# First convolution of a two-layer MetaFormer: a ring of four transposed strips and a new order of the step

## The chip, the cores and the metric

The kernel runs on one core of one Trainium2 chip. The metric is the device time of one execution in microseconds (us). The profile is one execution taken by the hardware profiler; its times are counted from the start of its span.

## The reference, cut to what matters

Two layers, each a convolution-like mixer and then a mixture of experts. Only the first mixer is touched by the change. It computes, for every pixel of a 4 x 128 x 128 image with 128 channels, an attention over its 3 x 3 neighbourhood and adds the nine results back to the neighbours:

```python
K, HEADS, C, K2 = 3, 4, 128, 9
att = einsum('bhwc,oc->bhwo', x, w_qkv)              # 81 logits for each of 4 heads
att = softmax(att.reshape(B, N, HEADS, K2, K2) * scale, axis=-1)
v = einsum('pij,bnpj->bnpi', w_v, patches)           # nine shifted copies of x, each with its own matrix
out = einsum('bhnpq,bhnqd->bhnpd', att, v)
for p, (di, dj) in enumerate(3 x 3):                 # added back at the shifted place
    acc[:, :, di:di + H, dj:dj + W] += out[:, :, p]
return einsum('bhwc,oc->bhwo', acc[..., 1:H + 1, 1:W + 1], w_proj)
```

In the kernel a layer norm precedes it and a residual sum follows it. All of it is in f32.

## The kernel before, in words

`conv0_phase` is the first of four phases and works on strips of eight image rows, one strip a step, 68 steps: 64 strips and four to fill and empty the pipeline. The steps are a software pipeline written out by hand: in step s the strip s is normalised and transposed, strip s-1 gets its logits and softmax, and strip s-2 its values and sums. The loop (`Fori`) has two steps in its body, u = 0 and 1, so that buffers can alternate; each engine runs this loop on its own instruction stream, and semaphores alone order the engines. A step has four quarters k of 32 columns, each with four parts i.

- **TensorE**: for each (k, i), `logits` of one row in the first two quarters (L499), a `fill` (L517; 18 in a step, the values of the pixels, into one of two banks) and `accumulate(k, i)` (L537, and L545 for the ninth neighbour at the end of a quarter), which multiplies values by bands of attention weights of the quarter before. `project(k - 2)` (L564) stands at (2, 0) and (3, 0). `turn_x(0)` and `turn_x(1)` (L556) transpose the two halves of the normalised strip, at (3, 3) and at the end of the step. The transposed strip lies in `xT[u]`, one of two sets of buffers, while the fills of the same step read the old contents of `xT[u]` (strip s-2) and the logits read `xT[old]` (strip s-1).
- **ScalarE**: copies each fill out of its bank (`keep_fill`, L430), each quarter's sums into Y (`keep_acc`, L466, after the first fill of the next quarter), takes the exponentials (`exps`, L436), normalises the strip (`normal`, L442) and copies the transposes in three forms, shifted by a row each (`keep_x`, L452), after all fills of the step.
- **VectorE**: reads the logits (`logit_row`: maximum L314, difference L315), row statistics (L344, L350), the softmax sums (`norms`, L322 to L328), the bands (`bands(k)`, two halves of four tiles by `make_band`, L223, and `ninth_bands`), joins overlapping columns and rows of the sums (`join_cols` L306, `join_rows` L359) and adds the residual (`add_z`, L337). Its order is written out: join_cols(-2), logits row 0, statistics, row 1, moments, rows 2 and 3, bands(0), join_cols(-1), join_rows, rows 4 and 5, norms(0), rows 6 and 7, ninth_bands, bands(1), shift, join_cols(0), norms(1), bands(2), add_z(0), join_cols(1), bands(3), add_z(1).
- **GpSimd**: rstd by a power (L252), and after the first half of the transposes is copied it copies the edge rows between neighbouring strips (L254, L256); the next step's fills wait for that.
- **SyncE**: in order, the load of the next strip, the residual's load, the attention of a strip out to HBM in two parts (L204), its reload in band form as A (L210) and A8 (L213) for the next step, and the store of the result (L216).

TensorE's `project(g)` waits for `z_added`, so project(1) waits for VectorE's add_z(0); `logits(r)` waits for VectorE to have read row r-2; `accumulate(k, 0)` waits for both halves of its bands and for `join_cols` of the sums that lay in its bank:

```python
if i == 0:
    pe.wait_ge(acc_kept, s * 4 + k)
    pe.wait_ge(band_d, (s * 4 + k) * 2)
    pe.wait_ge(v_kept, s * NF + fills_before(k) + 2)
```

Of the kernel before, what the change touches and what calls it, by code (L numbers as in the profile page):

```python
# [7 lines left out]
ALU = mybir.AluOpType  # L8
# [22 lines left out]
BAND = 63  # L31
REGION = (SROWS + 2) * (QCOLS + 2)
# [43 lines left out]
def conv0_phase(nc, xp, wqkvT, wvT, wprojT, x1):  # L76
# [7 lines left out]
    with ExitStack() as ctx:  # L84
# [24 lines left out]
        xT = [[sb(f"xT{i}_{di}", [128, W + 2, SROWS]) for di in range(K)] for i in range(2)]  # L109
# [69 lines left out]
        def _(sp):  # L179
# [10 lines left out]
            with sp.Fori(0, STEPS0 // 2, 1) as it:  # L190
                for u in range(2):
# [36 lines left out]
        def _(pool):  # L228
# [17 lines left out]
            with pool.Fori(0, STEPS0 // 2, 1) as it:  # L246
                for u in range(2):
# [6 lines left out]
                    pool.tensor_tensor(xT[old][2][:, 1:W + 1, SROWS - 1], xT[u][1][:, 1:W + 1, 0],  # L254
                                       keep[:, bass.ds(s, 1)].to_broadcast((128, W)), ALU.mult)
                    pool.tensor_tensor(xT[u][0][:, 1:W + 1, 0], xT[old][1][:, 1:W + 1, SROWS - 1],  # L256
# [3 lines left out]
        def _(dve):  # L260
            for buf in (*xT[0], *xT[1], A[0], A8[0], V[1], V8, Y[0], Y[1], mask, band[1], acc_ps[1], band8):
                last = dve.memset(buf[:], 0.0)
# [21 lines left out]
            with dve.Fori(0, STEPS0 // 2, 1) as it:  # L284
                for u in range(2):
# [78 lines left out]
                    def bands(k):  # L364

                        dve.wait_ge(A_loaded[u][k], (it + u) * 64)
                        dve.wait_ge(acc_made, s * 4 + k)
                        for half in range(2):
                            js = slice(4 * half, 4 * half + 4)
                            make_band(dve, band[k % 2][:, js].rearrange("p j g h l -> p (j g h) l"),  # L370
                                      A[u][:, QTILES * k + 4 * half:QTILES * k + 4 * half + 4].rearrange("p j g x -> p (j g x)"),
                                      QTILES).then_inc(band_d, 1)
# [9 lines left out]
                    join_cols(-2)  # L382
# [3 lines left out]
                    moments_of()  # L386
                    logit_row(2)
                    logit_row(3)
                    bands(0)
                    join_cols(-1)  # L390
                    join_rows()
                    logit_row(4)
                    logit_row(5)
                    norms(0)
                    logit_row(6)
                    logit_row(7)
                    ninth_bands()
                    bands(1)
                    dve.wait_ge(rstd_ready, s + 1)
                    dve.scalar_tensor_tensor(shift[:], moments[:, :, 0], -1.0, rstd[:], ALU.mult, ALU.mult).then_inc(shift_ready, 1)  # L400
                    join_cols(0)
                    norms(1)
                    bands(2)
                    add_z(0)
                    join_cols(1)
                    bands(3)
# [4 lines left out]
        def _(act):  # L411
# [3 lines left out]
            with act.Fori(0, STEPS0 // 2, 1) as it:  # L415
                for u in range(2):
# [29 lines left out]
                    def keep_x(g):  # L446

                        act.wait_ge(xT_turned, s * 2 + g + 1)
                        for di in (1, 0, 2):

                            first, end = max(4 * g, di - 1), min(4 * g + 4, SROWS + di - 1)
                            last = act.activation(xT[u][di][:, 1:W + 1, first + 1 - di:end + 1 - di],  # L452
                                                  turn_ps[:].rearrange("c (w r) -> c w r", r=4)[:, :, first - 4 * g:end - 4 * g], ACT.Copy)
# [14 lines left out]
                    for f, (k, i) in enumerate(FILLS):  # L468
                        keep_fill(f)
                        if i == 0:  # L470
                            keep_acc(k - 2)
                        if (k, i) == (1, 4):
# [3 lines left out]
                        if (k, i) in ((2, 2), (2, 3), (3, 0), (3, 1)):  # L476
                            r = 2 * ((2, 2), (2, 3), (3, 0), (3, 1)).index((k, i))
                            normal(r)
                            normal(r + 1)
                    keep_x(0)  # L480
                    keep_x(1)

        @block.tensor
        def _(pe):
# [3 lines left out]
            with pe.Fori(0, STEPS0 // 2, 1) as it:  # L488
                for u in range(2):
# [1213 lines left out]
```

## Time and profile before

| | us |
|---|---|
| median of three runs | 9682.26 |
| lowest, highest | 9656.12, 9692.58 |
| the profiled execution | 9646.93 |
| its span in the profile | 9645.2 |
| first convolution: first and last edge copy of GpSimd | 88.29, 3755.60 |

The profile gives, for each instruction, start, length, engine and line, and the idle time of its engine just before with what ended it. "PE" is TensorE's matmuls, "PEld" its weight loads, "DVE" VectorE, "ACT" ScalarE, "POOL" GpSimd, "SPq" SyncE's queue. "issue" as a releaser means that the engine waited for nothing that the profile shows. Each f32 matmul of the code stands as two in the counts.

### The profile page before, as it was taken

Reading aid. Unit: us, or ns where it says so; the run is one execution under the profiler, and the core shown is the slowest. Engines: PE = TensorE matmul, PEld = TensorE weight load, DVE = VectorE, ACT = ScalarE, POOL = GpSimd, SP = SyncE. Lnnn points to the kernel's source line nnn. Section 1 sums busy time; section 2 is a strip of 40 time slices with the busy share of each in tenths; the row PEclk is TensorE's granted clock in tenths of the full one; section 3 lists DMA queues with packets and bytes.
Section 4 is the critical chain, followed back from the end, with each engine's and each line's share of the span. In section 5 each row is a group of like instructions: output and inputs, shape, how many; then the busy total and the mean of one; then the engine's idle time right before and its main releaser. Section 6 shows DMA issues by size and latency. Waiting matters only on the chain. (4 is left out here: it accounts for less than half of the span.)

```text
span 9645.2 us, 369222 instructions
## 1 busy us (share of the span) xinstructions
PE 7623.2 (79%) x141914; PEld 5789.9 (60%) x141914; DVE 6363.2 (66%) x22160; ACT 4891.8 (51%) x15052; POOL 2840.0 (29%) x2469
## 2 busy tenths in 40 slices
PE   6777777777777776639398989999898979896658
PEld 5666666666666664229266656666566656663248
DVE  7777777777767777980366656666566656667951
ACT  3333334333333333320187867877687868784310
POOL 0000000000000001220265655555565646563221
PEclk9889889888989897555599989999899989996555
DMA  2333323333333332233011111111111111112232
GB/s 73 82 79 79 86 76 85 79 78 86 78 82 80 79 85 77 81 83 105 20 28 29 28 28 27 25 32 26 28 31 27 30 31 28 29 29 58 81 92 74
DMA packets 1115468, 562.47 MB, mean 58 GB/s; under 512 B 455664, under 2 KB 1077812, under 8 KB 1113840
## 3 DMA queue, kind: packets, MB, share of 16 engines
q1 hardware_dynamic: 1109744, 535.27, 21.8%
q8 instruction: 1183, 19.38, 0.8%
q0 software_dynamic: 4096, 4.17, 0.2%
q14 instruction: 445, 3.65, 0.1%
HBM read 375.83 MB, written 162.33 MB: 56 GB/s over the span
## 5 line engine op out<-in xcount | busy, mean ns | idle before, releaser
L1330 POOL TENSOR_TENSOR c_prob<-c_prob,c_inv 128x784 f32<-128x784 f32 x1024 | 1528.3, 1492 | 1493.5 <-DVE c_inv L1445 1493.5
L1527 ACT ACTIVATE c_prob<-c_score,c_low 128x196 f32<-128x196 f32 x4096 | 1815.6, 454 | 89.4 <-DVE c_low L1385 89.4
L430 ACT ACTIVATE c_V<-c_v_ps 128x512 f32<-128x512 f32 x1224 | 732.4, 598 | 2039.7 <-PE c_v_ps L517 2034.5
L517 PE MATMUL c_v_ps<-c_wv,c_xT 128*32 128x128 f32 x39168 | 1474.5, 292 | 110.8 <-issue 109.9
L517 PEld LDWEIGHTS c_v_ps<-c_wv,c_xT 128*32 128x32 f32 x39168 | 1197.4, 118 | 377.7 <-issue 262.7
L223 DVE TENSOR_TENSOR c_band<-c_A,c_mask 128x2016 f32<-128x2016 f32 x612 | 1349.4, 2252 | 0.0
L1567 PE MATMUL c_probT_ps<-c_ident,c_prob 128*98 128x128 f32 x8192 | 1137.5, 283 | 0.0
L537 PE MATMUL c_acc_ps<-c_band,c_V 128*32 128x60 f32 x34816 | 759.6, 229 | 412.2 <-DVE c_band L223 360.0
L1567 PEld LDWEIGHTS c_probT_ps<-c_ident,c_prob 128*98 128x98 f32 x8192 | 873.5, 130 | 239.4 <-issue 211.0
L537 PEld LDWEIGHTS c_acc_ps<-c_band,c_V 128*32 128x32 f32 x34816 | 655.8, 118 | 501.7 <-DVE c_band L223 264.8
L1445 DVE RECIPROCAL c_inv<-c_total 128x4 f32<-128x4 f32 x1024 | 179.7, 176 | 1160.6 <-ACT c_prob L1527 630.7
L1515 ACT ACTIVATE c_probT<-c_probT_ps 98x512 f32<-98x512 f32 x1024 | 613.1, 599 | 586.0 <-PE c_probT_ps L1567 586.0
L1385 DVE CUSTOM_DVE_ANT_0 c_score<-c_score_ps,c_bias_in 128x196 f32<-128x196 f32 x3072 | 906.4, 351 | 2.0 <-issue 2.0
L254 POOL TENSOR_TENSOR c_xT<-c_xT,c_keep 128x128 f32<-128x128 f32 x68 | 31.8, 468 | 2819.4 <-ACT c_xT L452 2819.4
L1527 ACT ACTIVATION_READ_ACCUMULATOR c_prob<-c_score,c_low 128x1 f32 x4096 | 813.2, 199 | 0.0
L1556 PE MATMUL c_score_ps<-c_kwin,c_q_pair 32*128 32x196 f32 x8192 | 649.9, 387 | 107.5 <-DVE c_low L1385 92.7
L1463 DVE COPY c_probT<-c_probT_ps 98x512 f32<-98x512 f32 x1024 | 701.4, 685 | 30.3 <-PE c_probT_ps L1567 29.8
L1625 PE MATMUL c_both_ps<-c_probT,c_value 128*32 128x128 f32 x16384 | 669.1, 282 | 1.4 <-ACT c_attT L1541 1.4
L1612 PE MATMUL c_both_ps<-c_wv,c_xwin 128*98 128x128 f32 x4096 | 654.0, 284 | 12.2 <-ACT c_attT L1541 12.2
L499 PE MATMUL c_logit_ps<-c_wrot,c_xT 128*32 128x324 f32 x4352 | 476.4, 507 | 205.8 <-issue 117.2
L1556 PEld LDWEIGHTS c_score_ps<-c_kwin,c_q_pair 32*128 32x128 f32 x8192 | 329.5, 188 | 488.0 <-issue 317.1
L1612 PEld LDWEIGHTS c_both_ps<-c_wv,c_xwin 128*98 128x98 f32 x4096 | 510.1, 169 | 67.1 <-issue 19.7
(203 smaller groups left out, 12448.1 us busy)
## 6 DMA issues: line engine op xcount, KB each, us to landing
att_hbm<-c_att SPq DMA_DIRECT2D x136, 648.0 KB
c_A<-att_hbm SPq DMA_DIRECT2D x1088, 72.0 KB, 2.3
c_xs<-x SPq DMA_DIRECT2D x72, 512.0 KB, 4.5
c_xin<-xp SPq DMA_DIRECT2D x69, 512.0 KB, 5.6
c_xres<-xp SPq DMA_DIRECT2D x68, 512.0 KB
x<-c_xout SPq DMA_DIRECT2D x68, 512.0 KB
f_xg<-x SPq DMA_DIRECT2D x68, 512.0 KB, 4.2
f_xg<-out SPq DMA_DIRECT2D x68, 512.0 KB, 4.1
```

Of the source, the lines that this page charges most:

```text
L223: return dve.tensor_tensor(out.rearrange("p j (r s) -> p j r s", s=K2), bcast(src.rearrange("p (j s) -> p j s", s=K2), 2, BAND // K2), bca ...
L430: act.activation(dst.rearrange("p j c -> p (j c)"), v_ps[f % 2][:], ACT.Copy).then_inc(v_kept, 1)
L517: last = pe.matmul(v_ps[f % 2][32 * p:32 * p + 32, C * t:C * t + C], xT[u][di][:, 4 * j + dj:4 * j + dj + 4, :].rearrange("c w r -> c (w r ...
L537: pe.matmul(place_of[32 * h:32 * h + 32, :, 4 * j:4 * j + 6], V[(k - 1) % 2][:, g, j, 32 * h:32 * h + 32], band[(k - 1) % 2][:, j, g, h, 0 ...
L1330: pool.tensor_tensor(prob[m % 4][:], prob[m % 4][:], bcast(inv[m % 4][:], 2, NKEY), ALU.mult).then_inc(prob_ready, 1)
L1385: last = dve.tensor_tensor_reduce(score[i % 2][:, p, :], score_ps[p][:, 0:NKEY], bias_of(i)[:, p].rearrange("q k r -> q (k r)"), 1.0, MASK ...
L1463: dve.tensor_copy(probT[m % 2][0:KHALF, 2:4].rearrange("k p h q -> k (p h q)"), probT_ps[1][0:KHALF, :]).then_inc(probT_kept_d, 1)
L1527: last = act.activation(prob[m % 4][:, p, :], score[m % 2][:, p, :], ACT.Exp, bias=low[m % 4][:, p:p + 1], scale=-1.0, accum_out=total[m % ...
L1556: last = pe.matmul(score_ps[p][:, 0:NKEY], q_pair[u % 2][32 * p:32 * p + 32, bc].rearrange("c h q -> c (h q)"), kwin[u % SLOTS][32 * p:32 ...
L1567: last = pe.transpose(probT_ps[half][0:KHALF, at:at + 128], prob[m % 4][:, p, KHALF * k:KHALF * k + KHALF], ident[:])
L1612: last = pe.matmul(value_ps[0:KHALF, C * k:C * k + C], xwin[v % SLOTS][:, BS * vc + WIN // 2 * k:BS * vc + WIN // 2 * (k + 1), :].rearrang ...
L1625: last = pe.matmul(att_ps[32 * p:32 * p + 32, :], value[m % 2][:, k, 32 * p:32 * p + 32], probT[m % 2][:, p, k, :], start=(k == 0), stop=( ...
```

## The change

`xT` gets four sets of buffers (RING = 4) and every engine's loop body four steps, so that step s writes `xT[slot]` while fills read `xT[slot - 2]` and logits `xT[slot - 1]`. The transposes move from (3, 3) and the end of the step to (3, 0) and (3, 2), ahead of that part's accumulation; ScalarE copies them after the fills (3, 1) and (3, 3) and normalises one fill earlier. ScalarE copies a quarter's sums ahead of the first fill of the next quarter, not behind it. VectorE makes bands in halves that stand apart, between logits rows, and TensorE's accumulation starts on the first half and asks for the second at i = 2; join_cols(-2) moves behind the moments, shift behind bands(0), ninth_bands and join_cols(-1) with join_rows ahead of row 5. VectorE clears six more buffers at the start.

```diff
+RING = 4
-        xT = [[sb(f"xT{i}_{di}", [128, W + 2, SROWS]) for di in range(K)] for i in range(2)]
+        xT = [[sb(f"xT{i}_{di}", [128, W + 2, SROWS]) for di in range(K)] for i in range(RING)]
...
-            with sp.Fori(0, STEPS0 // 2, 1) as it:
-                for u in range(2):
+            with sp.Fori(0, STEPS0 // RING, 1) as turn:
+                for slot in range(RING):
+                    it, u = turn * (RING // 2) + slot // 2, slot % 2
...
-            for buf in (*xT[0], *xT[1], A[0], A8[0], V[1], V8, Y[0], Y[1], mask, band[1], acc_ps[1], band8):
+            for buf in (*xT[0], *xT[1], *xT[2], *xT[3], A[0], A8[0], V[1], V8, Y[0], Y[1], mask, band[1], acc_ps[1], band8):
...
-                    def bands(k):
-                        dve.wait_ge(A_loaded[u][k], (it + u) * 64)
-                        dve.wait_ge(acc_made, s * 4 + k)
-                        for half in range(2):
+                    def bands(k, half):
+                        if half == 0:
+                            dve.wait_ge(A_loaded[u][k], (it + u) * 64)
+                            dve.wait_ge(acc_made, s * 4 + k)
...
-                    join_cols(-2)
                     logit_row(0)
                     statistics()
                     logit_row(1)
                     moments_of()
+                    join_cols(-2)
                     logit_row(2)
+                    bands(0, 0)
                     logit_row(3)
-                    bands(0)
+                    bands(0, 1)
+                    dve.wait_ge(rstd_ready, s + 1)
+                    dve.scalar_tensor_tensor(shift[:], moments[:, :, 0], -1.0, rstd[:], ALU.mult, ALU.mult).then_inc(shift_ready, 1)
+                    logit_row(4)
+                    ninth_bands()
                     join_cols(-1)
                     join_rows()
-                    logit_row(4)
                     logit_row(5)
                     norms(0)
                     logit_row(6)
+                    bands(1, 0)
                     logit_row(7)
-                    ninth_bands()
-                    bands(1)
-                    dve.wait_ge(rstd_ready, s + 1)
-                    dve.scalar_tensor_tensor(shift[:], moments[:, :, 0], -1.0, rstd[:], ALU.mult, ALU.mult).then_inc(shift_ready, 1)
+                    bands(1, 1)
                     join_cols(0)
                     norms(1)
-                    bands(2)
+                    bands(2, 0)
+                    bands(2, 1)
                     add_z(0)
                     join_cols(1)
-                    bands(3)
+                    bands(3, 0)
+                    bands(3, 1)
                     add_z(1)
...
-                            last = act.activation(xT[u][di][:, 1:W + 1, first + 1 - di:end + 1 - di],
+                            last = act.activation(xT[slot][di][:, 1:W + 1, first + 1 - di:end + 1 - di],
...
                     for f, (k, i) in enumerate(FILLS):
-                        keep_fill(f)
                         if i == 0:
                             keep_acc(k - 2)
+                        keep_fill(f)
...
-                        if (k, i) in ((2, 2), (2, 3), (3, 0), (3, 1)):
+                        if (k, i) in ((2, 1), (2, 2), (2, 3), (3, 0)):
...
-                    keep_x(0)
-                    keep_x(1)
+                        if (k, i) in ((3, 1), (3, 3)):
+                            keep_x(i // 2)
...
-                                             xT[old][1][:, 1 + g:1 + W:4, r],
+                                             xT[slot - 1][1][:, 1 + g:1 + W:4, r],
...
-                                                 xT[u][di][:, 4 * j + dj:4 * j + dj + 4, :].rearrange("c w r -> c (w r)"), wv_sb[:, q, :],
+                                                 xT[slot - 2][di][:, 4 * j + dj:4 * j + dj + 4, :].rearrange("c w r -> c (w r)"), wv_sb[:, q, :],
...
                             pe.wait_ge(acc_kept, s * 4 + k)
+                            pe.wait_ge(band_d, (s * 4 + k) * 2 - (1 if k else 0))
+                            pe.wait_ge(v_kept, s * NF + fills_before(k) + 2)
+                        if i == 2:
                             pe.wait_ge(band_d, (s * 4 + k) * 2)
-                            pe.wait_ge(v_kept, s * NF + fills_before(k) + 2)
...
-                            if (k, i) == (3, 3):
-                                turn_x(0)
+                            if (k, i) in ((3, 0), (3, 2)):
+                                turn_x(i // 2)
                             accumulate(k, i)
...
-                    turn_x(1)
```

GpSimd's edge copies take `xT[slot - 1]` and `xT[slot]` for `xT[old]` and `xT[u]`.

## Rows read from the trace of the kernel before

**Rows 1.** Timeline, GpSimd: start, length, engine, line, operation, idle before and releaser.

```profile
88.29 0.47 POOL L254 TENSOR_TENSOR c_xT<-c_xT,c_keep 128x128 f32<-128x128 f32 x1 [40.14 <-ACT c_xT L452]
...
3755.60 0.47 POOL L254 TENSOR_TENSOR c_xT<-c_xT,c_keep 128x128 f32<-128x128 f32 x1 [41.08 <-ACT c_xT L452]
```

**Rows 2.** Busy time per stretch: even and odd step; each engine, clock, DMA, GB/s.

```profile
2001.38:2062.70 61.32, 45.74 (x1433) 38.23 (x1433) 40.20 (x62) 21.71 (x39) 2.52 (x3) 0.81 0.31 76
2062.70:2113.57 50.87, 41.44 (x1436) 34.67 (x1432) 40.40 (x62) 20.50 (x38) 2.54 (x4) 0.93 0.34 85
```

**Rows 3.** Table of waits, VectorE, 1000 to 3600 us: total, times, longest.

```profile
DVE c_Y L306 <- ACT c_Y L466: 522.1, 86, 14.5
```

**Rows 4.** Timeline of the odd step from its first logits.

```profile
2063.24 0.82 PE L499 MATMUL c_logit_ps<-c_wrot,c_xT 128*32 128x324 f32 x8
...
2065.59 0.44 ACT L466 ACTIVATE c_Y<-c_acc_ps 128x320 f32<-128x320 f32 x1
2066.06 0.18 DVE L306 TENSOR_TENSOR c_Y<-c_Y,c_acc_ps 128x20 f32<-128x20 f32 x1 [7.08 <-ACT c_Y L466]
...
2080.04 0.50 DVE L314 TENSOR_REDUCE c_peak<-c_logit_ps 128x36 f32<-128x324 f32 x1 [1.31 <-PE c_logit_ps L499]
...
2089.72 0.63 PE L537 MATMUL c_acc_ps<-c_band,c_V 128*32 128x60 f32 x32 [2.67 <-DVE c_band L223]
...
2094.14 1.03 PE L537 MATMUL c_acc_ps<-c_band,c_V 128*32 128x60 f32 x32 [1.17 <-DVE c_band L223]
...
2095.24 0.76 DVE L322 TENSOR_TENSOR c_part<-c_expo 128x576 f32<-128x576 f32 x1 [1.16 <-ACT c_expo L436]
```

**Rows 5.** Timeline of the even step from its first logits.

```profile
2005.86 1.31 PE L499 MATMUL c_logit_ps<-c_wrot,c_xT 128*32 128x324 f32 x8 [3.56 <-issue]
...
2009.01 1.28 ACT L430 ACT_TABLE_LOAD   x1 [5.09 <-PE c_v_ps L517]
...
2011.27 0.18 DVE L306 TENSOR_TENSOR c_Y<-c_Y,c_acc_ps 128x20 f32<-128x20 f32 x1 [12.28 <-ACT c_Y L466]
...
2021.56 0.46 PE L545 MATMUL c_acc_ps<-c_band,c_V 32*32 32x60 f32 x9 [3.33 <-issue]
```

**Rows 6.** Timeline of the last quarter of the odd step.

```profile
2104.06 0.68 DVE L337 TENSOR_TENSOR c_xout<-c_xres,c_z_ps 128x512 f32<-128x512 f32 x1
...
2104.89 1.13 PE L564 MATMUL c_z_ps<-c_wproj,c_Y 128*128 128x128 f32 x8
...
2110.16 1.07 PE L517 MATMUL c_v_ps<-c_wv,c_xT 128*32 128x128 f32 x28 [1.11 <-issue]
...
2114.39 0.65 PE L556 MATMUL c_turn_ps<-c_ident,c_xhat 128*128 128x128 f32 x4 [1.04 <-ACT c_xT L452]
```

**Rows 7.** Timeline: three bands, the attention, and SyncE's first and last load after it.

```profile
2087.42 6.58 DVE L223 TENSOR_TENSOR c_band<-c_A,c_mask 128x2016 f32<-128x2016 f32 x3
...
2098.30 1.51 DVE L328 TENSOR_TENSOR c_att<-c_expo,c_total 128x1296 f32<-128x1296 f32 x1
...
2109.94 3.31 SPq L210 DMA_DIRECT2D c_A<-att_hbm  x4
...
2123.26 0.45 SPq L213 DMA_DIRECT2D c_A<-att_hbm  x1
```

**Rows 8.** Timeline, VectorE at the start of the program.

```profile
5.45 0.93 DVE L262 MEMSET c_xT<- 128x1040 f32 x1 [0.17 <-issue]
6.54 0.93 DVE L262 MEMSET c_xT<- 128x1040 f32 x1 [0.16 <-issue]
```

**Rows 9.** Table of waits, TensorE, 1000 to 3600 us.

```profile
PE c_logit_ps L499 <- issue: 84.4, 24, 3.9
```

**Rows 10.** DMA view, 1000 to 3600, then 2094 to 2116: packets, MB, share.

```profile
q8 instruction: 570, 9.34, 1.5%
...
q8 instruction: 6, 0.10, 2.3%
...
c_A<-att_hbm SPq DMA_DIRECT2D x2, 36.0 KB, 2.6
```

More of the change, by code:

```diff
@@ L245, in _ @@
             pool.wait_ge(consts_d, 2)
-            with pool.Fori(0, STEPS0 // 2, 1) as it:
-                for u in range(2):
+            with pool.Fori(0, STEPS0 // RING, 1) as turn:
+                for slot in range(RING):
+                    it, u = turn * (RING // 2) + slot // 2, slot % 2
                     s = it * 2 + u
@@ L253, in _ @@
                     pool.wait_ge(xT_kept, s * 2 + 3)
-                    pool.tensor_tensor(xT[old][2][:, 1:W + 1, SROWS - 1], xT[u][1][:, 1:W + 1, 0],
+                    pool.tensor_tensor(xT[slot - 1][2][:, 1:W + 1, SROWS - 1], xT[slot][1][:, 1:W + 1, 0],
                                        keep[:, bass.ds(s, 1)].to_broadcast((128, W)), ALU.mult)
-                    pool.tensor_tensor(xT[u][0][:, 1:W + 1, 0], xT[old][1][:, 1:W + 1, SROWS - 1],
+                    pool.tensor_tensor(xT[slot][0][:, 1:W + 1, 0], xT[slot - 1][1][:, 1:W + 1, SROWS - 1],
                                        keep[:, bass.ds(s, 1)].to_broadcast((128, W)), ALU.mult).then_inc(edges_ready, 1)
@@ L282, in _ @@
             last.then_inc(consts_d, 1)
-            with dve.Fori(0, STEPS0 // 2, 1) as it:
-                for u in range(2):
+            with dve.Fori(0, STEPS0 // RING, 1) as turn:
+                for slot in range(RING):
+                    it, u = turn * (RING // 2) + slot // 2, slot % 2
                     s = it * 2 + u
@@ L362, in join_rows @@
                                                  done[:, 1, :], ALU.mult, ALU.add).then_inc(y_ready, 1)
-                    def bands(k):
-                        dve.wait_ge(A_loaded[u][k], (it + u) * 64)
-                        dve.wait_ge(acc_made, s * 4 + k)
-                        for half in range(2):
[L369 to L372, printed above, removed]
+                    def bands(k, half):
+                        if half == 0:
+                            dve.wait_ge(A_loaded[u][k], (it + u) * 64)
+                            dve.wait_ge(acc_made, s * 4 + k)
+                        js = slice(4 * half, 4 * half + 4)
+                        make_band(dve, band[k % 2][:, js].rearrange("p j g h l -> p (j g h) l"),
+                                  A[u][:, QTILES * k + 4 * half:QTILES * k + 4 * half + 4].rearrange("p j g x -> p (j g x)"),
+                                  QTILES).then_inc(band_d, 1)
                     def ninth_bands():
@@ L414, in _ @@
             act.sem_inc(xT_kept, 2)
-            with act.Fori(0, STEPS0 // 2, 1) as it:
-                for u in range(2):
+            with act.Fori(0, STEPS0 // RING, 1) as turn:
+                for slot in range(RING):
+                    it, u = turn * (RING // 2) + slot // 2, slot % 2
                     s = it * 2 + u
@@ L475, in _ @@
                             exps(1)
[L476 to L477 removed]
+                        if (k, i) in ((2, 1), (2, 2), (2, 3), (3, 0)):
+                            r = 2 * ((2, 1), (2, 2), (2, 3), (3, 0)).index((k, i))
                             normal(r)
                             normal(r + 1)
[L480 to L481 removed]
+                        if (k, i) in ((3, 1), (3, 3)):
+                            keep_x(i // 2)
         @block.tensor
@@ L487, in _ @@
             pe.wait_ge(consts_d, 2)
-            with pe.Fori(0, STEPS0 // 2, 1) as it:
-                for u in range(2):
+            with pe.Fori(0, STEPS0 // RING, 1) as turn:
+                for slot in range(RING):
+                    it, u = turn * (RING // 2) + slot // 2, slot % 2
                     s = it * 2 + u
```

## The prediction

> **What bounds the kernel now.** The change touches only the first convolution, so I read where that phase stands first. GpSimd's first edge copy comes once per step of its loop: the first at 88.29 us and the last of 68 at 3755.60 us [rows 1]. That is 67 steps in 3667.3 us, **54.74 us a step**. The busy time of two neighbouring steps comes next [rows 2]: an even one (first of a loop turn) of 61.32 us, an odd one of 50.87 us. VectorE works 40.2 and 40.4 us in them, so its work is the same and its idle time (21 and 10.5 us) is what differs; TensorE is busy for 45.7 and 41.4 us at a granted clock of 0.81 and 0.93. No engine fills the step: the bound is a ring of waits that closes once a step. The table of waits says which: VectorE idled 522 us in 47 steps before the first joining of columns (L306), for ScalarE's copy of the sums, 11 us a step [rows 3].
>
> The timeline tells why [rows 4], in the odd step. TensorE starts the logits at 2063.24, but VectorE reads them only behind the join at 2066.06, which waits for ScalarE to finish two copies of transposes, one fill and then the sums: 2.8 us, after an idle time of 7.08. In the even step [rows 5] TensorE itself stands 3.56 us with nothing to wait for but its code (the loop's branch), ScalarE loads its table (1.28 us) ahead of the fill, and VectorE has idled 12.28 us when it starts at 2011.27, 5.4 us behind the logits. At the step's other end [rows 6] add_z(0) ends at 2104.74, project(1) may start only then (2104.89), and from there TensorE takes until 2115.04 (2114.39 + 0.65) for the rest of the quarter with both transposes.
>
> **The change part by part.** I sum one regular step (no branch before it) along the new ring: logits(0), VectorE's work up to add_z(0), TensorE from project(1) to the next logits(0).
>
> *Sums copied first, join moved behind the moments.* VectorE no longer needs ScalarE to start. logits(0) take 0.82 us in the full clock [rows 4]; with about 0.1 us of signalling VectorE starts 0.95 us behind their start, in place of 2.8 (odd) or 5.4 (even). keep_acc waits for an accumulation that TensorE ends ahead of the fill it used to follow, so it delays no fill; were it late, the fills behind it on ScalarE would be late by its 0.45 us.
>
> *VectorE's stretch.* From 2066.06 to 2104.74 are 38.7 us, of which 1.31 and 1.16 us are waits (logits, exponentials) [rows 4, 6]: **36.2 us** of work. The change reorders it and adds nothing but the split of a wait; the six halves of bands stay of 2.2 us (6.58 for three [rows 7]). From TensorE's logits(0) this makes 0.95 + 36.2 = 37.2 us.
>
> *TensorE's stretch.* From 2063.24 to 2104.89 are 41.65 us, of which it waited 2.67 and 1.17 us for bands [rows 4]. Halves let accumulation k start 2.2 us earlier, so I take both waits away: 37.8, and add the first transposes, which move ahead of project(1): 0.65 [rows 6]: **38.4 us**, 1.2 more than VectorE's. Waits for code are in it. Some of these will fall into other waits: I take the middle, **37.8**, with both ends kept.
>
> *The tail.* 2104.89 to 2115.04 is 10.15 us; one of the two transposes leaves (0.65): **9.5 us**. I claim no more. turn_x(1) now comes before the last accumulation but still waits for ScalarE's three copies of the first half, which follow fill 15; that wait was 1.04 us and is about as long at its new place. The fourth quarter's fills queue behind it on TensorE, and nobody but logits(0) waits for them. The second half's copies go under the start of the next step, where logits(4) need them some 9 us later: nothing.
>
> *The ring of four* makes the overlap legal: strip s is written while s-2 is read and s-1 feeds logits. Six more clears of 0.93 us, 1.09 apart, stand on VectorE's start [rows 8]: **+6.5 us**, once.
>
> *The loop's branch.* One per four steps in place of two. It costs TensorE 84.4 / 24 = 3.5 us [rows 9]; the first logits then take 1.31 us, not 0.82 [rows 4, 5]. With the 3.33 us code wait in the even step [rows 5], if all of it shows, 7.3 us, and without it 4.0. VectorE wants logits row 4 about 12 us into a step (2078.73 - 2066.06 without one row of 1.0, [rows 4]), while the even step's code wait ended 16 us into it, so most of that wait shows: I take **6 us**. ScalarE's table load falls on keep_acc, whose join VectorE now reaches 5 us after row 0: nothing.
>
> *Others.* shift moves up to the end of bands(0); it needs rstd from GpSimd, whose whole work of a step is 2.54 us [rows 2], and VectorE gets there two halves of bands (4.4 us) and two logits rows after the moments: nothing, else up to 2.5 us. The normalisation one slot earlier needs only shift. SyncE's order is unchanged; it sees xhat_ready earlier, and its loads of the next strip are behind the loads of A anyway. ninth_bands moves up before row 5 and is the one edit with a thin cover (see the last rival).
>
> **Sum.** Regular step 37.8 + 9.5 = 47.3; with a quarter of the branch's 6, 48.8 us. Saved (54.74 - 48.8) x 67 = 398 us, less 6.5. Against the profiled execution's 9646.93 us (span 9645.2) that is 9255 us. The runs' median is 35 us above that execution: **9290 us**.
>
> The code is weighed here on its own. In the loop the instruction queue moved 570 blocks, 9.34 MB [rows 10]: 16.4 KB each and 12 a step for some 2866 instructions of TensorE [rows 2], and the 22 us from 2094 had 6, one per 3.7 us. TensorE also waits for code away from the branch (3.33 us at 2021.56, 1.11 at 2110.16 [rows 5, 6]). The Trainium skill, "Runtime: NRT & Kernel Launch", Instruction fetch mechanics, says that code comes in 16 KiB blocks, mostly hidden because issue is slower than filling, and that a taken branch out of the window stalls for a fetch. The branch rows agree with it; the other two waits do not agree with the hiding.
>
> **Rivals.**
> - *Code is hidden once the other waits go*: the ring is VectorE's alone, 37.2 + 9.5 = 46.7, branch at its low end 4.0 / 4: 47.7, 472 us saved: **9217 us**. For: most code waits stand beside waits for VectorE. Against: 1.11 us in the dense tail. By the skill's rule of hidden fetches this is the result; the trace speaks half against it.
> - *Code is the bound*: 12 blocks at 4.1 us (3.7 in the dense stretch, 4.56 on average now, 2600 / 570) are 49.2 us, with 6 / 4 of branch 50.7: 271 us saved, **9420 us**. For: the blocks already come at 3.7 us wherever TensorE runs freely. Against: the early part of an odd step is not held up beyond its 1.31 us.
> - *The longer body costs the other engines*: if VectorE's or ScalarE's loop code stays on the chip for two steps but not for four, each turn may begin with a 3.5 us load for them too: 17 x 3.5 = 60 us, **9350 us**; where it falls under TensorE's own branch wait it costs nothing. The Trainium skill, "Advanced Engine Details and Errata", ISA Cache, gives engines other than TensorE 32 KB in two lines of 256 instructions; no row here shows a fetch of theirs.
> - *Nothing much changes*: the idle time returns, as a longer wait for project(1) or turn_x(1), all but some 20 us: **9660 us**.
> - *Slower, through ninth_bands*: VectorE takes them in order ahead of row 5, and they need every A8 load. In the odd step the attention was done at 2099.81, the first load issued at 2109.94, the last ended its issue at 2123.71, and landing takes 2.6 us [rows 7, 10]: 26.5 us. In the new step they are due 4.9 (add_z(0) behind the attention) + 9.5 + 13.0 us (row 5 at 2078.73 with its wait off, 2066.06 taken off, 0.6 for joins that now follow and the shift, 0.95) = 27.4 us later. The margin is 0.9 us. From 27.4 us on each microsecond is one of the step. It becomes slower than before at 33.3 (5.9 us over the forecast's step); at 37, with loads held up by a denser step, the step is 58.4 and the run **9934 us**. For: the thin margin. Against: almost 7 us more are needed, and SyncE's queue is as it was.
>
> **How the numbers follow.** Forecast 0.48, code hidden 0.20, code the bound 0.17, longer body 0.07, nothing 0.04, slower 0.04. The range goes from below the code-hidden case (its branch fully covered by other waits: 40 us less) to just over the code-bound one: 9180 to 9430. A measurement of this kernel can tell about 0.5% (48 us) from no change. Faster 0.92, same 0.04, slower 0.04.
>
> **What would show it.** GpSimd's edge copies should come 47 to 48 us apart, with one step in four some 6 us longer; VectorE's big wait should be row 0 for logits (L314's counterpart, about 5 us) and not the join for ScalarE; TensorE's branch wait should occur 17 times; the tail from add_z(0) to the next logits should be 9 to 10 us. VectorE waiting for A8's loads by microseconds, or TensorE's code waits growing in number while its waits for bands vanish, would show a rival. Wrong by most: if the regular step stays above 50 us.

## The result and the profile after

The changed kernel takes **9220.15 us** (median; 9216.67 to 9232.70), against 9678.56 us before. The ratio is **0.9531**, 95% interval 0.9514 to 0.9549. The forecast was 9290 us, 70 too many, inside its range. The profiled execution takes 9221.83 us (span 9220.1), 425 us less than that of before.

GpSimd's edge copies, which answer to [rows 1]: the first, one turn of the loop, and the last of 68.

```profile
86.12 0.47 POOL L257 TENSOR_TENSOR c_xT<-c_xT,c_keep 128x128 f32<-128x128 f32 x1 [34.77 <-ACT c_xT L462]
...
2165.03 0.47 POOL L257 TENSOR_TENSOR c_xT<-c_xT,c_keep 128x128 f32<-128x128 f32 x1 [38.15 <-ACT c_xT L462]
...
2216.69 0.48 POOL L257 TENSOR_TENSOR c_xT<-c_xT,c_keep 128x128 f32<-128x128 f32 x1 [36.60 <-ACT c_xT L462]
...
2264.84 0.48 POOL L257 TENSOR_TENSOR c_xT<-c_xT,c_keep 128x128 f32<-128x128 f32 x1 [37.47 <-ACT c_xT L462]
...
2311.95 0.47 POOL L257 TENSOR_TENSOR c_xT<-c_xT,c_keep 128x128 f32<-128x128 f32 x1 [35.42 <-ACT c_xT L462]
...
3336.90 0.47 POOL L257 TENSOR_TENSOR c_xT<-c_xT,c_keep 128x128 f32<-128x128 f32 x1 [38.23 <-ACT c_xT L462]
```

The loop takes (3336.90 - 86.12) / 67 = 48.52 us a step, for 54.74 before. The turn shown begins with the step behind the branch, 51.66 us, and goes on with 48.15 and 47.11. Over all turns the means of the four steps are 51.67 behind the branch and 46.69, 47.93 and 47.97: 47.53 for a regular step, 4.1 us more behind a branch.

The busy time of the last step of a turn and of the one behind the branch, as [rows 2]:

```profile
2116.23:2165.03 48.80, 40.91 (x1433) 35.31 (x1434) 40.21 (x62) 20.54 (x39) 2.54 (x3) 0.93 0.36 91
2165.03:2216.73 51.70, 41.27 (x1433) 34.84 (x1434) 40.24 (x62) 22.00 (x40) 2.58 (x4) 0.93 0.35 87
```

VectorE's work is the same 40.2 us; its idle time has fallen from 10.5 and 21 us to 8.6 and 11.5, and the granted clock of the step behind the branch is 0.93, where the even step had 0.81. Over the loop the clock has risen too, from 0.89 (1000 to 3600 us) to 0.95 (1000 to 3200 us). A part of TensorE's shorter stretches can be this clock rather than the new order; no run separates the two.

The tables of waits, VectorE and then TensorE, 1000 to 3200 us (45 steps), as [rows 3, 9]:

```profile
DVE c_peak L318 <- PE c_logit_ps L510: 324.5, 123, 10.2
DVE c_part L326 <- ACT c_expo L446: 21.6, 19, 2.2
DVE c_band L225 <- DMA c_A<-att_hbm: 0.6, 2, 0.4
```

```profile
PE c_v_ps L528 <- issue: 103.3, 115, 3.2
PE c_acc_ps L558 <- issue: 89.7, 80, 3.2
PE c_acc_ps L550 <- issue: 59.8, 59, 3.2
PE c_logit_ps L510 <- issue: 45.3, 13, 4.0
PE c_turn_ps L569 <- ACT c_xT L462: 39.5, 46, 0.9
PE c_z_ps L577 <- DVE c_xout L341: 35.1, 29, 2.2
PE c_acc_ps L550 <- DVE c_band L225: 5.8, 10, 0.9
```

The wait for ScalarE's copy of the sums (522 us in [rows 3]) is gone from VectorE's table. It now waits for the logits themselves, 324.5 / 45 = 7.2 us a step, of which 5.6 us are spent ahead of row 0. TensorE's wait for bands is down to 5.8 us in all. What stands in its place is its code: the three "issue" rows away from the branch make 252.8 us, 5.6 a step. The branch's own wait counts 13 times, as there are half as many branches. The same rows of the kernel before, 1000 to 3600 us (47 steps), where the "issue" rows made 171.7 us, 3.6 a step:

```profile
PE c_acc_ps L537 <- DVE c_band L223: 248.2, 109, 5.0
PE c_v_ps L517 <- issue: 74.4, 92, 2.7
PE c_acc_ps L545 <- issue: 64.4, 60, 3.5
PE c_acc_ps L537 <- issue: 32.9, 50, 2.7
```

That "issue" means code here can be read from the trace. Of TensorE's 208 waits of this kind over 0.5 us in the changed kernel, 1000 to 3200 us, nine in ten end 1.2 to 1.7 us after a block of its instruction queue has landed; of moments spread evenly, nine in ten lie 0.2 to 4.3 us after one.

One regular step in the timeline, with the stations of [rows 4, 6]:

```profile
2023.06 0.83 PE L510 MATMUL c_logit_ps<-c_wrot,c_xT 128*32 128x324 f32 x8
2024.04 0.50 DVE L318 TENSOR_REDUCE c_peak<-c_logit_ps 128x36 f32<-128x324 f32 x1 [3.81 <-PE c_logit_ps L510]
...
2051.69 0.76 DVE L326 TENSOR_TENSOR c_part<-c_expo 128x576 f32<-128x576 f32 x1 [1.12 <-ACT c_expo L446]
...
2060.51 0.68 DVE L341 TENSOR_TENSOR c_xout<-c_xres,c_z_ps 128x512 f32<-128x512 f32 x1
...
2061.34 1.13 PE L577 MATMUL c_z_ps<-c_wproj,c_Y 128*128 128x128 f32 x8 [1.60 <-DVE c_xout L341]
...
2065.64 0.66 PE L569 MATMUL c_turn_ps<-c_ident,c_xhat 128*128 128x128 f32 x4 [0.87 <-ACT c_xT L462]
...
2070.29 0.30 PE L558 MATMUL c_acc_ps<-c_band,c_V 32*32 32x60 f32 x5 [1.19 <-issue]
...
2070.52 0.82 PE L510 MATMUL c_logit_ps<-c_wrot,c_xT 128*32 128x324 f32 x8
...
2071.50 0.49 DVE L318 TENSOR_REDUCE c_peak<-c_logit_ps 128x36 f32<-128x324 f32 x1 [5.29 <-PE c_logit_ps L510]
```

VectorE starts 0.98 us behind the logits, works until 2061.19 (37.15 us with one wait of 1.12), and the tail runs from 2061.34 to the next logits at 2070.52, 9.2 us. TensorE stood 1.60 us for add_z(0), then 0.87 for ScalarE's copies of the first transposes and 1.19 for code, both in the tail. The step shown has a long tail: over the 35 steps from 1000 to 3200 us that do not end at a branch, TensorE takes 39.3 us from logits(0) to project(1), and the tail is 8.2 us on average (7.7 to 9.5). In 31 of the 35, project(1) starts some 0.15 us after add_z(0) has ended.

The step behind the branch, as [rows 5]:

```profile
2170.19 1.28 ACT L476 ACT_TABLE_LOAD   x1 [1.05 <-issue]
...
2172.27 1.31 PE L510 MATMUL c_logit_ps<-c_wrot,c_xT 128*32 128x324 f32 x8 [3.87 <-issue]
...
2173.74 0.50 DVE L318 TENSOR_REDUCE c_peak<-c_logit_ps 128x36 f32<-128x324 f32 x1 [8.93 <-PE c_logit_ps L510]
...
2183.87 0.31 PE L558 MATMUL c_acc_ps<-c_band,c_V 32*32 32x60 f32 x9 [1.12 <-issue]
```

The branch itself is as long as before (3.87 us) and the logits take 1.31 us again, but VectorE follows 1.47 us behind them in place of 5.4; the table load lies on ScalarE's copy, where nobody waits; and the code wait at the end of the first quarter is 1.12 us in this turn, not 3.33. Over all turns that wait is no shorter than before, as the account of the prediction below shows.

VectorE at the start of the program, the last of twelve clears and the first logits row, as [rows 8]:

```profile
13.09 0.93 DVE L265 MEMSET c_xT<- 128x1040 f32 x1 [0.17 <-issue]
...
44.16 0.50 DVE L318 TENSOR_REDUCE c_peak<-c_logit_ps 128x36 f32<-128x324 f32 x1 [1.94 <-PE c_logit_ps L510]
```

and the same first row in the kernel before, behind its wait for ScalarE:

```profile
41.52 0.18 DVE L306 TENSOR_TENSOR c_Y<-c_Y,c_acc_ps 128x20 f32<-128x20 f32 x1 [5.86 <-ACT c_Y L466]
41.74 0.50 DVE L314 TENSOR_REDUCE c_peak<-c_logit_ps 128x36 f32<-128x324 f32 x1
```

The instruction queues in the loop, 1000 to 3200 us, packets and MB, as [rows 10]:

```profile
q8 instruction: 531, 8.70, 1.6%
q14 instruction: 116, 0.95, 0.1%
```

### The profile page after: what moved, and what is told of

The parts are those of the page before. It is cut to its first block and busy times, and to the rows that moved or that the text cites. A ratio compares the mean times of both kernels' runs of the same rounds, so it can differ in the third digit from the quotient of the medians.

```text
span 9220.1 us, 369245 instructions
## 1 busy us (share of the span) xinstructions
PE 7440.9 (81%) x141914; PEld 5663.8 (61%) x141914; DVE 6360.1 (69%) x22166; ACT 4884.0 (53%) x15035; POOL 2844.0 (31%) x2469
## 5 line engine op out<-in xcount | busy, mean ns | idle before, releaser
L528 PE MATMUL c_v_ps<-c_wv,c_xT 128*32 128x128 f32 x39168 | 1432.5, 283 | 163.4 <-issue 162.9
L528 PEld LDWEIGHTS c_v_ps<-c_wv,c_xT 128*32 128x32 f32 x39168 | 1170.0, 114 | 415.3 <-issue 290.3
L318 DVE TENSOR_REDUCE c_peak<-c_logit_ps 128x36 f32<-128x324 f32 x544 | 267.9, 492 | 466.7 <-PE c_logit_ps L510 460.7
```

Of the source, the lines that this page charges most:

```text
L528: last = pe.matmul(v_ps[f % 2][32 * p:32 * p + 32, C * t:C * t + C], xT[slot - 2][di][:, 4 * j + dj:4 * j + dj + 4, :].rearrange("c w r -> ...
```

## The experiments

All times are medians of four executions; the median of before lay between 9665.6 and 9678.6 us in the groups of runs. "Changed" is the changed kernel, 9220 us.

**The ring alone.** The kernel before with the buffers and loop of the change, everything else in its old place.

```diff
-            with pe.Fori(0, STEPS0 // 2, 1) as it:
-                for u in range(2):
+            with pe.Fori(0, STEPS0 // RING, 1) as turn:
+                for slot in range(RING):
+                    it, u = turn * (RING // 2) + slot // 2, slot % 2
```

> The kernel before with nothing but the ring of four strips and the loop body of four steps; transposes, copies and bands stand where they stood. Theory (the branch is a cost per turn, and a turn is halved): before, even steps took 8.3 us longer than odd ones on average (58.95 against 50.65 us between GpSimd's edge copies); with one branch in four steps 17 of 34 are gone, 17 x 8.3 = 141 us, about 9538 us. Rival (the longer body costs the other engines a code load at each turn): 17 x 3.5 = 60 us of that come back, about 9598 us. If the ring alone gave most of the change's 458 us, below 9350 us.

9554.88 us (9546.39 to 9564.37), ratio 0.9886 (0.9866 to 0.9906): 111 us, halfway between the gains of the two theories (141 and 81). That is 6.5 us for each of the 17 branches taken away, not the 8.3 by which even and odd steps differed; in this trace the step behind the branch is 57.8 us, 6.0 more than the mean of the other three, and the first edge copy comes 7.3 us later than before (95.59), about what the six clears take. The ring with its longer body alone is a quarter of the gain.

**Transposes back.** The changed kernel with turn_x and keep_x at the end of the step.

```diff
-                            if (k, i) in ((3, 0), (3, 2)):
-                                turn_x(i // 2)
+                            if (k, i) == (3, 3):
+                                turn_x(0)
                             accumulate(k, i)
...
+                    turn_x(1)
```

> The changed kernel with the transposes back at (3, 3) and at the end of the step, ScalarE's copies of them behind all fills. Theory (the step is a ring of VectorE's stretch and TensorE's tail; the transposes' place matters by the one transpose that returns to the tail, 0.65 us, and by up to 1 us of waiting for ScalarE): 0.65 to 1.6 us a step, 9265 to 9330 us. Rival (the overlap of transposes with the fills is the main gain): half or more of the 458 us is lost, 9450 us or more.

9207.16 us (9200.40 to 9227.83), ratio 0.9527 (0.9504 to 0.9550): no difference from the changed kernel. Neither theory expected that. TensorE's table of waits of this run, same stretch:

```profile
PE c_z_ps L577 <- DVE c_xout L341: 59.9, 42, 2.2
PE c_turn_ps L569 <- ACT c_xT L462: 8.9, 11, 1.0
```

The wait of the second transposes for ScalarE, 39.5 us in the changed kernel's tail, is 8.9 us here, which pays for the transpose that returned; the rest shows as a longer wait for add_z(0), 59.9 for 35.1. With the ring, the copies and the halves in place, the transposes' new place brings nothing.

**Sums copied behind the fill.**

```diff
-                        if i == 0:
-                            keep_acc(k - 2)
                         keep_fill(f)
+                        if i == 0:
+                            keep_acc(k - 2)
...
+                    join_cols(-2)
                     logit_row(0)
...
-                    join_cols(-2)
                     logit_row(2)
```

> The changed kernel with ScalarE's copy of the sums back behind the quarter's first fill and join_cols(-2) back at the head of VectorE's step. Theory (VectorE's start is on the ring): it starts 1.9 us later in a regular step and about 4 us later behind the branch, where the table load falls ahead of the copy: (3 x 1.9 + 4) / 4 = 2.4 us a step, 165 us, about 9385 us. Rival (TensorE with its code is the bound and VectorE follows it with slack): less than half of that, below 9300 us.

9302.50 us (9300.38 to 9321.73), ratio 0.9628 (0.9607 to 0.9649): 82 us, half of the theory's and on the rival's bound. VectorE's old wait is back:

```profile
DVE c_Y L310 <- ACT c_Y L476: 350.0, 46, 13.9
```

It is 350 us, 25 more than the wait for logits that it replaces. VectorE starts later, but a part of that was slack: of its waits for logits, the later rows' too, only 14.0 us are left. What remains reaches add_z(0), for which TensorE now waits 53.6 us in place of 35.1.

**Whole bands.**

```diff
                         if i == 0:
-                            pe.wait_ge(band_d, (s * 4 + k) * 2 - (1 if k else 0))
+                            pe.wait_ge(band_d, (s * 4 + k) * 2)
...
-                        if i == 2:
-                            pe.wait_ge(band_d, (s * 4 + k) * 2)
...
-                    bands(1, 0)
                     logit_row(7)
+                    bands(1, 0)
                     bands(1, 1)
```

bands(0) likewise behind row 3.

> The changed kernel with whole bands: both halves of bands(0) behind row 3 and of bands(1) behind row 7, and TensorE's accumulation waits for both. Theory (TensorE's stretch up to project(1) is about as long as VectorE's): it gets the bands of quarter 1 3.2 us later, of which some 1.5 us are its wait for add_z(0) now: 1.2 to 2 us a step, 9300 to 9355 us. Rival 1 (VectorE alone sets the step): no change, 9220 us. Rival 2 (TensorE alone): all 3.2 us, 9435 us.

9355.46 us (9349.98 to 9365.93), ratio 0.9678 (0.9658 to 0.9698): 135 us, the theory's upper end. TensorE's wait for bands returns, 116.3 us for 5.8:

```profile
PE c_acc_ps L548 <- DVE c_band L225: 116.3, 44, 4.2
```

So VectorE's later start and TensorE's later bands each cost something: the two stretches up to add_z(0) are about as long, and neither alone sets the step.

**Both of these**, the two diffs above in one kernel.

> The changed kernel with both undone, the copies of sums behind the fill with join_cols(-2) first, and whole bands. If the two edits act apart, their single losses add: 9220 + 82 + 135 = 9437 us. If one covers the other's place (VectorE late at its start, TensorE late at the bands: only the later of the two counts), about the loss of the larger one, 9355 us. If each is worth more without the other, towards the ring alone: 9500 us or more, and the 127 us of the change's gain that the single edits leave unexplained lie in their interplay.

9404.41 us (9399.51 to 9410.08), ratio 0.9721 (0.9704 to 0.9738): 184 us, for 217 if they simply added. They act nearly apart. From the ring alone, 9555, to here are 150 us that belong to the edits left: the place of the transposes with the earlier normalisation, and ninth_bands, shift and join_rows in their new order. VectorE's wait for exponentials, 1000 to 3200 us, in the ring alone and then in this run:

```profile
DVE c_part L326 <- ACT c_expo L441: 85.1, 41, 2.6
DVE c_part L326 <- ACT c_expo L446: 7.8, 10, 1.5
```

It falls by some 1.8 us a step and lies at norms(1), behind bands(1). In the old order ninth_bands stood ahead of bands(1), so their move is the likely place of much of the 150 us; no run moves them alone, and this is not shown.

**add_z(0) earlier.** An edit beyond the change: ahead of bands(2) in place of behind it.

```diff
+                    add_z(0)
                     bands(2, 0)
                     bands(2, 1)
-                    add_z(0)
```

> The changed kernel with add_z(0) ahead of bands(2), so that project(1) no longer waits for it. If TensorE's stretch is the longer one, only TensorE's wait for add_z(0) goes, 35.1 us in 45 steps, 0.8 us a step: 53 us at most, about 9170 us. If VectorE's stretch up to add_z(0) sets the step, the tail starts with the first half of bands(2) in place of add_z(0), 2.2 us earlier: 120 to 150 us, below 9100 us. If the code's supply sets it, the wait comes back as a wait for code: no change, 9220 us.

9158.20 us (9151.83 to 9169.59), ratio 0.9474 (0.9453 to 0.9496): 62 us. The row of TensorE's wait for add_z(0) is gone and the step is shorter by about what stood in it, not by 2.2 us: with that wait away TensorE is the longer one.

**Less for TensorE.** The ninth sums of quarters 0 and 1 left out.

```diff
-                        for j in range(QTILES):
+                        for j in range(QTILES if k > 1 else 0):
                             for h in range(HEADS0):
```

> The changed kernel without the ninth neighbour's sums in quarters 0 and 1 (128 of some 1432 pairs of load and matmul a step; its output lacks them). It takes 2 us of work and 1.07 blocks of code, some 3.8 us at 3.6 us a block, from TensorE ahead of project(1) and nothing from VectorE. If VectorE's stretch sets the step: no change, 9220 us. If the two are about as long (theory): 1 to 2 us a step, 9085 to 9150 us. If TensorE's code alone sets it: 3.8 us a step, about 8960 us.

9131.05 us (9122.56 to 9133.64), ratio 0.9444 (0.9423 to 0.9465): 89 us, 1.3 a step of the 3.8 taken away. TensorE's waits for VectorE take the rest, 69.4 and 54.4 us for 35.1 and 5.8:

```profile
PE c_z_ps L577 <- DVE c_xout L341: 69.4, 42, 2.2
PE c_acc_ps L550 <- DVE c_band L225: 54.4, 34, 3.4
```

Seen from this side too an edit pays for little over a microsecond before the other engine holds the step.

**Half the columns.** The fills' work halved at the same code.

```diff
-    v_ps[f % 2][32 * p:32 * p + 32, C * t:C * t + C], ... wv_sb[:, q, :]
+    v_ps[f % 2][32 * p:32 * p + 32, C * t:C * t + C // 2], ... wv_sb[:, q, 0:C // 2]
```

> The changed kernel with every fill's matmuls on 64 columns in place of 128: the same instructions and the same code, half the columns that pass through the array (half of the values are left out of its output, and the two fill banks are cleared at the start). If TensorE is held by its code's supply (a block of code each 3.5 to 3.7 us): no change, within 30 us of 9220 us. If the fills' work holds it (18 fills of some 0.82 to 1.05 us a step, more than half of TensorE's time), 2 to 4 us a step: 9080 us or less.

9193.31 us (9174.25 to 9200.59), ratio 0.9498 (0.9477 to 0.9519): 27 us, within what the theory of the code's supply allows. Busy time of the stretch from 1000 to 3200 us, this run and then the changed kernel (columns as in [rows 2]):

```profile
1000.00:3200.00 2200.00, 1607.32 (x65570) 1321.86 (x65571) 1839.96 (x2848) 951.01 (x1750) 118.81 (x136) 0.88 0.37 93
```

```profile
1000.00:3200.00 2200.00, 1818.75 (x64723) 1542.86 (x64715) 1810.97 (x2798) 950.28 (x1733) 115.65 (x137) 0.95 0.36 91
```

and this run's waits for code:

```profile
PE c_v_ps L528 <- issue: 206.4, 148, 3.9
PE c_acc_ps L558 <- issue: 121.1, 91, 2.9
PE c_acc_ps L550 <- issue: 112.6, 93, 4.1
```

TensorE is busy for 211 us less and waits for code for 440.1 us in place of 252.8: the work went, most of the time stayed as waits for code. VectorE does not hold the step in TensorE's place, as TensorE's waits for it are 34.1 (add_z(0)) and 11.4 us (bands), hardly more than the 35.1 and 5.8 of the changed kernel. And blocks of code come as before, 3.95 us apart in the median for 3.97. The granted clock is lower here (0.88 for 0.95), so some of the saving was lost to that, and the run does not separate it.

**Strip loads later.**

```diff
-                    sp.dma_start(xin[old][:], ...)
...
-                    sp.dma_start(xres[u][:], ...)
                     for part in range(2):
                         sp.wait_ge(att_ready, s * 2 + part + 1)
...
+                        if part == 0:
+                            sp.wait_ge(xhat_ready, s * 2)
+                            sp.wait_ge(z_added, s * 2)
+                            sp.dma_start(xin[old][:], ...)
+                            sp.dma_start(xres[u][:], ...)
```

> The changed kernel with SyncE's two loads of 512 KB a step (next strip, residual) moved behind the first part of the attention's store; the waits for bands that z_added implies are left out. Theory (these loads, issued 14 to 16 us into the step, hold up one block of TensorE's code, 6.2 us from one block to the next where 3.6 is usual, and VectorE then waits 2 us at row 5): 1 to 2 us a step, 70 to 135 us, 9085 to 9150 us, and VectorE's second wait for logits in the step gone. Rival (the loads hold up as much wherever they lie): no change, 9220 us.

9193.99 us (9177.87 to 9198.22), ratio 0.9505 (0.9483 to 0.9527): 26 us, a third of the least expected, and the intervals of the two ratios overlap. The long code wait is shorter: the longest of a step, 13 to 26 us behind the edge copy, is 1.0 us on average for 2.2, and the longest gap there from one block to the next 4.6 us for 6.0. VectorE's wait at row 5 is all but gone (1.7 us for 27.4 in 45 steps). But the three "issue" rows together fall only from 252.8 to 226.6 us, so most of the wait comes back as other waits for code, and the residual now lands too late for add_z(0):

```profile
DVE c_xout L339 <- issue: 6.6, 10, 0.9
DVE c_xout L339 <- DMA c_xres<-xp: 5.0, 11, 0.6
```

The theory of what holds the block up fits; its price does not. The two rows of the late residual are 11.6 us in 45 steps, 0.26 a step, too little to explain what is missing.

**All steps in the body.**

```diff
-            with pe.Fori(0, STEPS0 // RING, 1) as turn:
-                for slot in range(RING):
-                    it, u = turn * (RING // 2) + slot // 2, slot % 2
+            with pe.Fori(0, STEPS0 // CBODY, 1) as turn:           # CBODY = STEPS0
+                for step in range(CBODY):
+                    slot = step % RING
```

> The changed kernel with all 68 steps in the body: no branch. Steps behind the branch are 4.1 us longer than the mean of the other three in the changed kernel's trace (51.67 against 47.53): 17 x 4.1 = 70 us less, about 9150 us. If the 13 MB of code cost more to bring in than a loop's (every engine now streams its code), the gain is smaller or none.

9153.60 us (9150.28 to 9154.49), ratio 0.9468 (0.9448 to 0.9488): 67 us for 70. The steps are now 47.45 us on average, and the four that made a turn differ little (47.1 to 47.8). Streaming the code costs nothing that shows.

**Together.** The whole body, add_z(0) early and the transposes back (each edit as above):

> The changed kernel with three edits that each were faster or no slower alone: all 68 steps in the body (67 us), add_z(0) ahead of bands(2) (62 us), transposes back at the end of the step (13 us, within the noise). If they act apart: 9220 - 142 = 9078 us. Rival (VectorE now comes to ninth_bands before A8 has landed; it waited 7 us in 45 steps with add_z(0) moved): 20 to 60 us of that come back, about 9120 us.

9061.72 us (9052.50 to 9074.49), ratio 0.9365 (0.9346 to 0.9385): 158 us below the changed kernel, a little more than the sum. The same with the next strip's load behind the first part of the attention (and without SyncE's waits for bands, as in the strip loads' run):

```diff
-                    sp.dma_start(xin[old][:], ...)
...
+                        if part == 0:
+                            sp.wait_ge(xhat_ready, s * 2)
+                            sp.dma_start(xin[old][:], ...)
```

> The same three edits, and of SyncE's two strip loads the next strip's moved behind the first part of the attention's store, the residual's left where it is (moved too, it came too late for add_z(0)). If half of the held-up code block is given back without the late residual: 1 us a step, 68 us less than the three edits alone, about 9010 us. If the residual's load alone holds the block up as long: as the three edits alone, 9078 us.

9047.72 us (9039.42 to 9052.36), ratio **0.9348** (0.9331 to 0.9365). The last edit's 14 us cannot be told from nothing by the intervals. This is the fastest version, 172 us below the changed kernel. VectorE's waits in it, 1000 to 3200 us:

```profile
DVE c_peak L320 <- PE c_logit_ps L514: 204.3, 87, 6.1
...
DVE c_band L225 <- DMA c_A<-att_hbm: 14.1, 13, 2.1
```

VectorE still waits for logits 204.3 us, for 324.5, and the thin cover of ninth_bands has started to show: 14.1 us for A8, where the changed kernel had 0.6.

## Why the prediction came out as it did

- **Start of VectorE's step**: 0.95 us behind the logits forecast, 0.98 in the row. Right. The 522 us of [rows 3] were read as the first join's alone, 11 us a step; the later joins of the line have 50 of them, and the first one's share is 472 us, 9.8 a step. No term of the sum rests on it. VectorE's big wait is now row 0 for logits, 5.6 us a step, as said (about 5).
- **VectorE's stretch**: 36.2 us of work forecast, 36.0 in the row (37.15 - 1.12). Right. That the two engines' stretches are about as long, so that neither alone sets the step, is borne out: whole bands, less for TensorE and add_z(0) earlier each gained or lost 0.9 to 2 us a step, less than the 2.2 to 3.8 us that each moved. But the forecast had TensorE's stretch the longer by 1.2 us, and in 31 of 35 regular steps project(1) follows on the end of add_z(0), so VectorE's side ends later. VectorE's waits inside its stretch, for later logits rows and for exponentials, were put at nothing and are 1.9 us a step. With them TensorE reaches project(1) at 39.3 us, not at the 37.8 taken as the middle.
- **The tail**: 9.5 us forecast, 9.2 in the row, but 8.2 on average, with the wait for ScalarE's copies inside it as said (0.87 us in the row). So it was put 1.3 us too long. That the transposes' move earns little followed from the sum; that it earns nothing was not forecast.
- **The regular step**: 47.3 forecast, 47.53 measured. This close agreement is in part luck, as the 1.5 us missing from the stretch and the 1.3 us too many in the tail cancel.
- **Code**: code hidden (9217 us) gave nearly the measured time, but for the wrong reason, as the waits for code have grown from 3.6 to 5.6 us a step, not vanished. Together with the vanished wait for bands this is the sign that the prediction named for the rival "code is the bound" (9420 us). The sign alone did not tell the two apart: the regular step came at 47.5 us, not at the rival's 49.2, and add_z(0) earlier, an edit of VectorE's order alone, moved the time by 62 us.
- **The branch**: the mis-sized term. 6 us forecast, 4.1 measured. It was the sum 3.5 + 0.5 + "most of" the 3.33 us code wait. That wait is not the branch's, as steps without a branch have it too. The longest code wait of a step, 13 to 26 us behind the edge copy, was 1.9 us on average before, in even and odd steps alike, and the 3.33 us of the row was one of the longest; in the changed kernel it is 2.3 us behind the branch and 2.2 to 2.3 in the other three steps. Without it the sum is 4.0, close to the measured 4.1. (6 - 4.1) / 4 x 67 = 32 us.
- **The clears**: + 6.5 us forecast, and they do end 6.6 us later, but the first logits row began at 44.16 for 41.74, only 2.4 later, as VectorE then waited 1.94 us for logits and not 5.86 for ScalarE. The first edge copy even came 2.2 us earlier than before (86.12, 88.29). The term should have been weighed against the wait that followed it. In the ring alone, which keeps the old order, that copy came 7.3 us later. The later phases, untouched, were 6 us shorter.
- **From the profiled execution to the median**: 35 us added, because before's median lay that far above its profiled execution. The changed kernel's lies 1.7 us below its own. From profile to profile the forecast was 9255 us for 9221.83; half of the miss is this step, a spread of before's executions taken for a property that a changed kernel keeps.
- **The longer body costs the other engines**: the mechanism is there, the price is not. The second instruction queue, with nothing in the loop before, now brings 2.6 blocks of 8.2 KB a step. The Trainium skill, "Advanced Engine Details and Errata", ISA Cache, gives engines other than TensorE 32 KB in two lines of 16 KB; the trace agrees that the longer body no longer stays, though its blocks are 8.2 KB and not the 16 KB that the page names. No wait of VectorE for code stands in its table, and ScalarE's only wait without a releaser, 14.3 us in 12 turns, lies ahead of its table load, where nobody waits.
- **Slower, through ninth_bands**: forecast as a margin of 0.9 us; the changed kernel waits there 0.6 us in 45 steps, and the faster versions run into it (14.1 us).
- **Left open**: of the 458 us, 111 are the ring's and 184 the copies' and the bands' together. The other 150 or so belong to edits that were not tried one by one on top of the ring, and the traces point at ninth_bands among them without showing it. How much of the whole is the higher granted clock (0.95 for 0.89) is open too; the transposes' place is worth nothing once the rest is there, which does not say what it is worth without.

## What to carry to other kernels

Where two engines take turns in a software pipeline, look for the ring that closes once a step, and sum both engines' stretches along it: when they are within a microsecond or two, each edit pays only until the other engine is the longer one. Count the waits that an edit moves into the ring as well as those that it takes out; the transposes' new place freed one and put another of the same size into the tail. An overhead added ahead of a wait, such as a clear at the start, costs only what is left after that wait. And before a wait is booked to a branch, look whether steps without a branch have it too.

## What the runs showed of the hardware

- TensorE's code is a resource of its own. At some 2866 instructions a step the queue brings 531 / 45 = 11.8 blocks of 16.4 KB, and with half the columns in the fills the time stayed within 0.3% while the waits for code rose from 5.6 to 9.8 us a step (at a granted clock of 0.88 for 0.95). The Trainium skill, "Runtime: NRT & Kernel Launch", Instruction fetch mechanics, calls the cost of crossing a block of code mostly hidden; in this loop it is not.
- A loop's branch made TensorE wait 3.5 to 4 us here (84.4 / 24 before, 3.87 in the changed kernel's row). A step behind a branch was 4.1 us longer than the others in the changed kernel and 6.0 in the ring alone, by what waits behind it; a body of 68 steps ran as fast per step (47.45 us) as the regular steps of one of four (47.53).
- Loads of two times 512 KB lengthen a code wait of an engine that does not use them until much later: moving them cut the longest gap there between two blocks of code from 6.0 to 4.6 us and the longest code wait from 2.2 to 1.0 us a step. All code waits away from the branch fell only from 5.6 to 5.0 us a step, and the time by 26 us, which the intervals of the two ratios do not tell from nothing.
